# Five engine queues of a state-space mixer with a routed feed-forward network: new placement of every piece, with more order tables

### Which function is being tuned?

```python
x = x + mixer(layernorm(x)); x = x + ffn(layernorm(x))      # x: 32 sequences x 256 x 128, f32

def layernorm(x): return (x - mean) / sqrt(var + 1e-5)
def mixer(x):                                   # 256 channels, 16 states
    xc, z = split(x @ in_proj_w.T)
    u = causal_conv(xc, conv_w, taps=4) + conv_b
    dt = clip(sigmoid(u @ dt_w.T + dt_b), 1e-4, 1)
    B, C = u @ B_w.T, u @ C_w.T
    for t in tokens:                            # each channel and each state n
        state = exp(clip(dt * A[n], -5, 5)) * state + dt * B[n] * u + 1e-6
        y = sum_n(state * C[n]) + D * u
    return (y * silu(z)) @ out_w.T
def ffn(x):                                     # 8 experts, top 2, hidden 256
    shared = silu(x @ sg.T) * (x @ su.T) @ sd.T
    p, idx = top_k(sigmoid(x @ router_w.T + bias), 2); p = p / sum(p)
    return shared + sum_over_top2(p * expert[idx](x))
```

### What does the change do?

Each engine gets ten order tables in place of three: one for each of steps -1, 0, 1 and 2, one for even and one for odd steps from 3 to 13, one each for 14, 15 and 16, and one for the later ones. All pieces stand in new orders; the counts of each name in a step, and so the slots, stay. The sum of variance and epsilon moves from GpSimd to VectorE; GpSimd no longer negates the mean but subtracts it. The constant 1e-6 of ScalarE's two state-input pieces becomes an immediate of Copy instead of a tile added by Identity. The rings of xn2 and xn2T keep their 4 places under names. In the diff the tables are cut to those of the steady stretch for PE and DVE.

```diff
-PE_SLOTS = (
-    "U h U G N i0 yb0 G G", "i1 X X h xnT i0 i1 yb1 h", "N i0 U u0 i1 v0 G U i0", "N N h i1 op N i0 X X",
-    "i1 h u1 X v1 X i0 i1 xn2T", "h logit i0 dt0 U f0 G U N", "i1 G G U dt1 f1 N h U", "X X N i0 i1 i0 h G U",
-    "i1 N bc N h i0 N G G", "i1 U z0 i0 G U i1 N X", "z1 X h i0 U cT h X G", "X i1 i0 X G rank U N h",
-    "i1 wT0 N X G wT1 i0 N U", "U h G i1 X i0 N i1 G", "X h U h h i0 i1")
-DVE_SLOTS = (
-    "stats1 P P P s0 s1 s0 t0 t1 yd0", "t0 C s1 t1 yd1 s0 C Q t0 Q", "Q Q s1 s0 t1 t0 C s1 P s0",
-    "t1 P C t0 x1 C C Q s1 stats2", "t1 s0 P s1 t0 t1 s0 s1 lg t0", "Q s0 t1 r C r t0 r s1 s0",
-    "P Q t1 s1 Q t0 r t1 r P", "r P C s0 r s1 r t0 P r", "t1 Q r s0 r s1 r C t0 r", "C t1 r s0 C P r s1 r t0",
-    "t1 s0 P P t0 C s1 r r C", "r r r P Q r r r s0 r", "Q r Q r Q t1 s1 r P Q", "t0 s0 t1 r t0 s1 C s0 t1 s1",
-    "Q C t0 t1 P C Q")
...
-PE_FIRST = (
-    "U X xnT G i0 i1 G u0 i0 N h", "v0 u1 v1 dt0 i1 U G X f0 U i0", "G dt1 U f1 h h U bc N N N",
...
-PE_LAST = (
-    "X G N X X", "h U yb0 yb1 G", "U op N G U", "N G xn2T N logit", "U X N X rank", "G U U N X", "G N G X U",
...
+PE_ORDER = (
+    ("G i0 xnT i1 X u0 v0 i0 G X u1 U i1 i1 G N N i0 X U v1 U U X N U N dt0 N h i1 N h N i0 i1 i1 G X G",
...
+    ("h U G X i0 N yb0 N G U i1 U h i0 i1 xnT G X yb1 i0 h G G u0 X i1 v0 U op N i0 N i0 N X h X i1 u1",
+     "v1 i1 i0 h U xn2T i1 h N i0 U U N logit h N i0 dt0 i1 f0 G G dt1 i1 f1 i0 h X i1 i0 U U X X h X N",
+     "bc G h U X i1 G i0 z0 N G i1 U X G z1 h i0 cT i1 N N G i1 X i0 U rank N U wT0 U h G h G wT1 X i0 G",
+     "h X i1 i0 G h X i1 X U i0 U h N N N i1",),
+    ("i0 h G N yb0 G G i1 N U U xnT N h U i0 N rank yb1 i1 i0 u0 v0 X i1 U i0 op i1 h u1 h v1 X i1 h i0",
+     "i0 xn2T N logit N X U X i1 i0 G dt0 i0 X N i1 X X U G U f0 h X G G h i1 dt1 i0 N f1 X h i1 U G U G",
+     "N U h i0 bc G G i1 z0 i0 U N X h N i1 i0 z1 U U i1 N h cT h X U X N G N N wT0 X h i1 i0 i0 X wT1 U",
+     "i1 G N G G i0 h X i1 U i0 X h G i1 h",),
...
+DVE_ORDER = (
+    ("t0 P P s0 Q P s0 s1 t0 s0 C t0 s0 Q C t0 t0 C Q C t1 s1 t0 C t1 Q Q s1 t1 P P s0 Q s1 P s1 P t0 t1",
...
+    ("C P Q s0 stats1 t0 Q Q s1 s0 t1 yd0 t0 s1 C t1 P C s0 yd1 s1 P t0 s0 t1 s1 P Q P t0 C t1 x1 s0",
+     "stats2 t0 s1 s0 t1 s1 P C t0 Q Q t1 s0 C s1 Q t0 lg s0 t1 t0 s1 s0 Q t1 t0 Q r Q s1 s0 r t1 P P C",
+     "P r C r t0 r r s1 r s0 t1 t0 s1 r C s0 r s1 r t1 r Q t0 r t1 r C Q s0 r s1 Q P r P P r P r r r P r",
+     "r C r r C r r C C r Q r C t0 s0 t1 C t0 s1 s0 t1 s1 t0 t1 s0 s1 Q r Q t0 r t1 P P",),
+    ("C C s0 P C r C stats1 s1 t0 Q r r s0 yd0 t1 s1 t0 t1 yd1 s0 s1 t0 Q t1 s0 s1 t0 s0 C P t1 x1 s1 Q",
+     "r Q C stats2 t0 t1 Q P P r P s0 r Q s1 r P t0 t1 s0 lg t0 C s1 r s0 t1 r Q s1 t0 t1 C r s0 s1 r t0",
+     "P s0 t1 P Q r P r t0 s1 s0 Q s1 t1 t0 t1 s0 Q r C r Q s1 t0 P t1 s0 C P P s1 r C r r r P r r C t0",
+     "t1 C P r s0 C s1 t0 Q P Q C s0 C Q Q t1 t0 r s1 s0 r Q t1 s1 r P t0 r r r r t1",),
...
@@ -290,10 +386,15 @@
             return b, g - gs[0]
 
 
-def in_turn(tables, k):
+def phase(k):
+
+    return k + 1 if k < 3 else 4 + k % 2 if k < GROUPS - 2 else min(k - GROUPS + 8, 9)
+
+
+def in_turn(orders, k):
 
     seen = {}
-    for line in tables[0 if k < 0 else 1 if k < GROUPS else 2]:
+    for line in orders[phase(k)]:
         for name in line.split():
             yield name, NS * k + seen.get(name, 0)
             seen[name] = seen.get(name, 0) + 1
...
-        eps = sb("eps", [P, 1])
-        nm1 = sb("nm1", [P, CHUNKS])
-        nm2 = sb("nm2", [P, CHUNKS])
...
-            def layer_norm(g, dst, src, mv, rs, nm, mv_done, stepped, done):
-
-                pool.wait_ge(mv_done, CHUNKS * (g + 1))
-                pool.tensor_scalar(rs[:], mv[:, :, 1], LN_EPS, 1.0, ALU.add, ALU.mult).then_inc(stepped, 1)
-                pool.tensor_scalar(nm[:], mv[:, :, 0], -1.0, 0.0, ALU.mult, ALU.add).then_inc(stepped, 1)
-                pool.wait_ge(stepped, 3 * g + 2)
-                pool.tensor_tensor(rs[:], rs[:], neg_half[:], ALU.pow).then_inc(stepped, 1)
-                pool.wait_ge(stepped, 3 * g + 3)
+            def layer_norm(g, dst, src, mv, rs, ve_done, powed, done):
+
+                pool.wait_ge(ve_done, g + 1)
+                pool.tensor_tensor(rs[:], rs[:], neg_half[:], ALU.pow).then_inc(powed, 1)
+                pool.wait_ge(powed, g + 1)
                 for c in range(CHUNKS):
-                    op = pool.tensor_scalar(dst[:, c], src[:, c], nm[:, c:c + 1], rs[:, c:c + 1],
-                                            ALU.add, ALU.mult)
+                    op = pool.tensor_scalar(dst[:, c], src[:, c], mv[:, c, 0:1], rs[:, c:c + 1],
+                                            ALU.subtract, ALU.mult)
                 op.then_inc(done, 1)
 
             pool.memset(neg_half[:], -0.5).then_inc(consts, 1)
-            pool.memset(eps[:], STATE_EPS).then_inc(eps_set, 1)
             pool.wait_ge(consts, 2)
-            layer_norm(0, xn, x_sb[:, 0], mv1, rs1, nm1, ln1_mv, ln1_step, xn_ready)
+            layer_norm(0, xn, x_sb[:, 0], mv1, rs1, ln1_var, ln1_pow, xn_ready)
             pool.memset(ysel[:], 0.0).then_inc(zeros_set, 1)
...
-                    op = act.activation(dBT[:, j % DBT_RING, c], wT[:, g % 2, c], ACT.Identity,
-                                        scale=bcT[:, g % 2, 0, c, n:n + 1], bias=eps[:])
+                    op = act.activation(dBT[:, j % DBT_RING, c], wT[:, g % 2, c], ACT.Copy,
+                                        scale=bcT[:, g % 2, 0, c, n:n + 1], bias=STATE_EPS)
                 op.then_inc(dbt_by_act, 1)
...
-                act.activation(input_bank(j, half)[:], rows[:, half * TOK:(half + 1) * TOK], ACT.Identity,
-                               bias=eps[:]).then_inc(db_by_act, 1)
+                act.activation(input_bank(j, half)[:], rows[:, half * TOK:(half + 1) * TOK], ACT.Copy,
+                               bias=STATE_EPS).then_inc(db_by_act, 1)
...
-            def norm_stats(g, src, mv, stats_done, mv_done):
+            def norm_stats(g, src, mv, rs, stats_done, mv_done, ve_done):
                 for c in range(CHUNKS):
                     dve.bn_stats(stats[:, c], src[:, c]).then_inc(stats_done, 1)
                 dve.wait_ge(stats_done, CHUNKS * (g + 1))
                 for c in range(CHUNKS):
                     dve.bn_aggr(mv[:, c], stats[:, c]).then_inc(mv_done, 1)
+                dve.wait_ge(mv_done, CHUNKS * (g + 1))
+                dve.tensor_scalar(rs[:], mv[:, :, 1], LN_EPS, None, ALU.add).then_inc(ve_done, 1)
 
             dve.wait_ge(x_loaded[0], 16)
-            norm_stats(0, x_sb[:, 0], mv1, ln1_stats, ln1_mv)
+            norm_stats(0, x_sb[:, 0], mv1, rs1, ln1_stats, ln1_mv, ln1_var)
             dve.wait_ge(a_ready, 1)
             dve.tensor_reduce(amin[:], A_sb[:].rearrange("p h n -> p (h n)"), AX.X, ALU.min).then_inc(amin_ready, 1)
             dve.wait_ge(amin_in_psum, 1)
-                for name, u in in_turn((DVE_FIRST, DVE_SLOTS, DVE_LAST), k):
+                for name, u in in_turn(DVE_ORDER, k):
```

More of the change, by code:

```diff
@@ L65 @@
 X1_RING = 6
+XN2_RING = 4
+XN2T_RING = 4
 ROUTE_RING = 5
@@ L68 @@
 ROUTE_STEPS = 26
-PE_SLOTS = (
[4 rows of a table removed]
-DVE_SLOTS = (
[5 rows of a table removed]
-ACT_SLOTS = (
[4 rows of a table removed]
[L89 to L92, removed]
[3 rows of a table removed]
-PE_FIRST = (
[4 rows of a table removed]
-DVE_FIRST = (
[4 rows of a table removed]
-ACT_FIRST = (
[4 rows of a table removed]
[L112 to L115, removed]
[3 rows of a table removed]
-PE_LAST = (
-    "X G N X X", "h U yb0 yb1 G", "U op N G U", "N G xn2T N logit", "U X N X rank", "G U U N X", "G N G X U",
[L121 to L134, removed]
+PE_ORDER = (
[36 rows of a table added]
+)
+DVE_ORDER = (
[35 rows of a table added]
+)
+ACT_ORDER = (
[35 rows of a table added]
+)
+POOL_ORDER = (
[18 rows of a table added]
+)
+SP_ORDER = (
[22 rows of a table added]
+)
 MISC_STAGE = {"xnT": 1, "u0": 1, "u1": 1, "dt0": 1, "dt1": 1, "bc": 1, "z0": 1, "z1": 1,
@@ L305, in misc_order @@
     for k in STEPS:
-        for name, u in in_turn((PE_FIRST, PE_SLOTS, PE_LAST), k):
+        for name, u in in_turn(PE_ORDER, k):
             if name in MISC_STAGE:
@@ L430, in build @@
         rs2 = sb("rs2", [P, CHUNKS])
-        nm2 = sb("nm2", [P, CHUNKS])
-        xn2 = sb("xn2", [P, 4, CHUNKS, DM])
-        xn2T = sb("xn2T", [P, 4, TOK])
+        xn2 = sb("xn2", [P, XN2_RING, CHUNKS, DM])
+        xn2T = sb("xn2T", [P, XN2T_RING, TOK])
         stage = dA[:].rearrange("p n h t -> p (n h t)")
@@ L523, in build @@
         ident_ready = sem("ident_ready")
-        eps_set = sem("eps_set")
         tri_set = sem("tri_set")
@@ L538, in build @@
         ln1_mv = sem("ln1_mv")
-        ln1_step = sem("ln1_step")
+        ln1_var = sem("ln1_var")
+        ln1_pow = sem("ln1_pow")
         xn_ready = sem("xn_ready")
@@ L561, in build @@
         ln2_mv = sem("ln2_mv")
-        ln2_step = sem("ln2_step")
+        ln2_var = sem("ln2_var")
```

(34 more changed lines are left out.)

### What did one profiled run look like?

How to read it: one execution, slowest core, us unless ns; L and a number is a source line. 1 busy time by engine, 2 the same in 40 slices (tenths; PEclk the granted TensorE clock), 3 DMA queues, 4 the chain that set the end, 5 groups by cost and what they waited for, 6 DMA issues and landing times.

```text
span 1291.5 us, 25659 instructions
## 1 busy us (share of the span) xinstructions
PE 1137.6 (88%) x8213; PEld 968.9 (75%) x8213; DVE 1119.6 (87%) x1788; ACT 958.3 (74%) x1510; POOL 905.7 (70%) x1242
## 2 busy tenths in 40 slices
PE   7879887899998999989999899989999898688893
PEld 4566666687887878787887788787887888677793
DVE  1899999999999799989999799989999899886432
ACT  4886766698978888887888788887888789664331
POOL 4656565866488885887688885887778885765554
PEclk9899999999999999989999999999999899989997
DMA  6433332366546665466655766465655666647874
GB/s 195 115 93 97 87 90 85 103 213 200 169 141 169 206 202 167 117 205 198 171 158 161 214 177 191 117 200 173 197 160 173 171 200 188 195 150 230 281 237 131
DMA packets 159896, 217.15 MB, mean 168 GB/s; under 512 B 15376, under 2 KB 90000, under 8 KB 159760
## 3 DMA queue, kind: packets, MB, share of 16 engines
q1 hardware_dynamic: 146672, 196.26, 50.8%
q0 software_dynamic: 8192, 16.79, 4.4%
q10 hardware_dynamic: 4896, 2.43, 0.6%
HBM read 186.26 MB, written 29.16 MB: 167 GB/s over the span
## 4 chain that ended last, share of the span: by engine, by line
PE 39%; DVE 25%; POOL 14%; issue 12%; ACT 9%; DMA 1%; POOLq 0%; DVEq 0%; SPq 0%; ACTq 0%
DVE p_db L1368 12%; PE p_y L1132 7%; DVE h L1379 7%; PE p_db L1116 6%; PE p_misc L1141 5%; POOL ysel L864 5%; PE p_gu L1292 4%; ACT dA L943 3%; POOL dBT L816 3%; PE p_gu L1283 3%; PE p_gu L1304 2%; PE p_misc L1178 2%; PE p_misc L1196 2%; PE p_misc L1152 2%; POOL xs_dram L850 1%
## 5 line engine op out<-in xcount | busy, mean ns | idle before, releaser
L1368 DVE TENSOR_TENSOR_SCAN p_db<-dA,p_db 128x512 f32<-128x512 f32 x512 | 608.1, 1213 | 57.2 <-PE p_db L1116 51.9
L1379 DVE TENSOR_TENSOR h<-p_db,c_wide 128x512 f32<-128x512 f32 x512 | 336.1, 677 | 6.0 <-issue 3.4
L943 ACT ACTIVATE dA<-dt_sb,A_sb 128x510 f32<-128x510 f32 x512 | 330.4, 709 | 10.6 <-DVE p_db L1368 9.9
L816 POOL TENSOR_SCALAR dBT<-wT,bcT 128x256 f32<-128x256 f32 x512 | 245.6, 480 | 86.7 <-ACT wT L981 25.5
L1116 PE MATMUL p_db<-ident,dBT 128*128 128x128 f32 x1536 | 232.8, 280 | 62.6 <-DVE h L1379 51.9
L1132 PE MATMUL p_y<-ident,h 128*128 128x128 f32 x2048 | 270.6, 278 | 3.8 <-DVE h L1379 3.8
L1116 PEld LDWEIGHTS p_db<-ident,dBT 128*128 128x128 f32 x1536 | 181.0, 144 | 117.3 <-issue 94.0
L1132 PEld LDWEIGHTS p_y<-ident,h 128*128 128x128 f32 x2048 | 237.6, 144 | 24.8 <-issue 15.1
L850 POOL DMA_INDIRECT xs_dram<-xn,slot x128 | 126.9, 992 | 127.1 <-DVE slot L1475 87.8
L864 POOL DMA_INDIRECT ysel<-ys_dram,slot x128 | 123.7, 967 | 57.2 <-issue 33.6
L805 POOL TENSOR_TENSOR dBT<-w_sb,b_wide 128x1024 f32<-128x1024 f32 x64 | 151.4, 2365 | 11.0 <-ACT p_db L1018 8.2
(11 more groups left out here) (211 smaller groups left out, 1604.4 us busy)
## 6 DMA issues: line engine op xcount, KB each, us to landing
c_wide<-rows_dram SPq DMA_DIRECT2D x256, 256.0 KB, 3.7
wring<-w_moe_dram SPq DMA_DIRECT2D x169, 384.0 KB, 4.0
b_wide<-rows_dram SPq DMA_DIRECT2D x64, 256.0 KB, 4.3
xt<-xs_dram SPq DMA_DIRECT2D x41, 256.0 KB, 4.2
ys_dram<-yo SPq DMA_DIRECT2D x34, 256.0 KB, 2.6
dA<-w_moe_dram SPq DMA_DIRECT2D x12, 384.0 KB, 5.0
x_sb<-x_dram SPq DMA_DIRECT2D x16, 256.0 KB, 4.2
out_dram<-x SPq DMA_DIRECT2D x15, 256.0 KB, 3.5
```

The lines of the kernel that those rows point to most:

```text
L816: op = pool.tensor_scalar(dBT[:, j % DBT_RING, c], wT[:, g % 2, c], bcT[:, g % 2, 0, c, n:n + 1], STATE_EPS, ALU.mult, ALU.add)
L943: act.activation(dst[:, :, 1:], src[:, :, 1:], ACT.Exp, scale=A_sb[:, half, n:n + 1]).then_inc(exp_done, 1)
L1368: dve.tensor_tensor_scan(input_bank(j, half)[:], dA[:, j % DA_RING, half], input_bank(j, half)[:], 0.0, ALU.mult, ALU.add).then_inc(scan_d ...
L1379: dve.tensor_tensor(h[:, j % H_RING, half], input_bank(j, half)[:], c_wide[:, j % C_RING], ALU.mult).then_inc(times_c, 1)
```

### How fast was the old version?

| | |
|---|---|
| median of 3 runs | 1296.89 us (1294.37 to 1297.47) |
| span of the profiled execution | 1291.5 us |
| PE (TensorE) busy | 1137.6 us, 88% |
| DVE (VectorE) busy | 1119.6 us, 87% |
| ACT (ScalarE) busy | 958.3 us, 74% |
| POOL (GpSimd) busy | 905.7 us, 70% |
| DVE scans | 608.1 us, 512 of 1213 ns |

### What happened to the run time?

The kernel now needs 0.85% more time.

The changed kernel took 1303.92 us (median of 7 runs, 1301.26 to 1311.63) against 1297.12 us (7 runs too, 1292.62 to 1299.64) before: a ratio of 1.0085, 95% interval 1.0056 to 1.0115; the two medians alone give 1.0052. It is slower by under 1%, and clear of noise. The profiled execution's span is 1301.7 us against 1291.5.

What follows compares the result with a forecast made beforehand. The prediction took VectorE to set the pace, with TensorE almost as full. From 1296.9 us it took 24 for steady even/odd orders and 6 for the ends, added 5 for the norm: 1272 us, range 1252 to 1298.

Steps and rivals of the forecast that it cites:

- the direction of the orders: All order tables: the new orders make the kernel faster, 24 us in the steady stretch and 6 us at the ends.
- the sum: Whole kernel: 1296.9 - 24 - 6 + 5 = 1272 us, from steady orders, end orders and the norm's VectorE operation.
- what the norm loses on GpSimd (two small operations) and gains on VectorE (one): Each norm: GpSimd loses two small operations, VectorE gains one as small as the 156 ns aggregate, 5 us at most.
- VectorE sets the pace: Steady stretch: VectorE is busy 137.77 of 147.8 us per two steps; orders can win only its idle 10 us.
- a price of at most 5 us: VectorE's added norm operation, as small as the 156 ns aggregate: 32 of them cost 5 us at most.
- 24 us from separate even and odd tables: Steady stretch, 236 to 1123 us: six pairs of steps, 4 us back in each, 24 us.
- 6 from those of the ends: Start and tail: VectorE has idle time, 32 us of the first 90; new tables there win 6 us.
- The stall that the prediction named: One step of two: w_sb late, TensorE stands 3.6 us before its transposes, VectorE's scan then waits 5.0 us.
- 4 us a pair: Each steady pair of steps: even and odd tables put GpSimd's products where they are ready, 4 us back.
- ScalarE's pieces about as long: ScalarE's pieces with the immediate constant: about as long as before, no term in the sum.
- The rival: Even or odd table: a piece ahead of its input stalls 2.5 us per pair, nothing won, 1312 us; slower given 0.14.

### Why the prediction of a faster kernel was wrong

The prediction was 1272 us; 1304 us were measured. The main cause: GpSimd's normalising operation, written with subtract in place of add of a negated mean, takes 786 ns in place of 445, four to a norm and 32 norms. With only that form taken back, everything else new, the kernel took 1261.5 us, 42 us less. So the direction of the orders was right, and what made the kernel slower is the one operation that the sum did not hold.

**The norm.** The prediction counted what the norm loses on GpSimd (two small operations) and gains on VectorE (one), and its sum had no term for the four large ones, whose shape and count did not change. That step failed. The operation had changed its ALU function and the place of its scalar. A run with subtract in the first norm, the mean read from adjacent places, and add in the second, the mean read from every second place, measured 784 and 440 ns: it is the function. Its added work is 4 x 0.341 x 32 = 44 us of GpSimd's time, less 6.4 us for the negation that it saved; GpSimd's busy time was 937.4 us against 899.8 with add. The span of the profiled executions grew by 41.9 us, 1259.8 to 1301.7.

**Why time of an engine with 72% busy reaches the end.** The prediction said that VectorE sets the pace, because it is busy 137.77 of 147.8 us in a pair of steps. It has the least slack on average; it does not follow that another engine's time is free. GpSimd's norm stands in a queue that is full there: in each of the ten steady steps between 374 and 1054 us of the changed kernel it began the first norm's power function under 0.1 us after the piece before it. In one of them it issues gathers, makes the state inputs and begins the power function 0.07 us after them. TensorE has the transposes of xn next in its fixed order and stands 2.63 us, the transposes that VectorE's yz needs stand behind them, and VectorE stands 3.26 us. With add, in the same step, these are 1.41 and 2.04 us. Over the span VectorE's wait for yz was 46.1 us against 21.9, and its wait for the router's logit, behind the second norm, 11.1 against 2.9. With subtract in the first norm alone the kernel took 1288.3 us: 27 us of the 42 are the first norm's, about 1.7 us a step where its operations lose 1.36, and the rest is the second's. With the new norm alone in the old orders (subtract, and epsilon on VectorE) the kernel took 1325.4 us, 31 us more than before; in the new orders the same two edits to the norm took it from 1273.4 to 1303.9 us, 30.5 more. So the cost does not hang on where the new orders put the norm.

**Why 42 us for 38 us of work.** A part is likely TensorE's clock. Steps 7 to 9 and steps 11 to 14, in the changed kernel and then with add (columns: window, length, busy us of TensorE, its weight loads, VectorE, ScalarE, GpSimd; clock; DMA):

```profile
522.20:743.10 220.90, 201.32 (x1482) 172.13 (x1481) 203.88 (x317) 167.27 (x275) 180.11 (x213) 1.00 0.55 166
822.10:1125.80 303.70, 278.44 (x2030) 239.65 (x2029) 275.24 (x441) 227.25 (x371) 240.00 (x287) 0.98 0.57 172
```

```profile
503.20:716.20 213.00, 201.53 (x1482) 172.27 (x1481) 203.79 (x318) 167.50 (x276) 173.09 (x219) 1.00 0.56 173
795.50:1085.70 290.20, 272.08 (x2030) 233.23 (x2029) 275.25 (x441) 226.80 (x371) 230.65 (x295) 1.00 0.57 180
```

GpSimd has 2.3 us more to do a step in both stretches. Where the clock is full in both kernels, a step is 2.6 us longer; where the changed kernel's clock is 0.98, a step is 3.4 us longer. In each of the steps 11 to 14 the changed kernel's clock fell to 0.50, which is 1.2 of 2.4 GHz, within 1 us of the end of TensorE's wait for xn. After the one that ended at 907.49 us it was 0.50 from 908.4 to 911.6, and the transposes that yz needs took 1.06 us, where they took 0.61 at full clock at 606.75:

```profile
907.49 0.63 PE L1267 MATMUL p_misc<-ident,xn 128*128 128x128 f32 x4 [2.63 <-POOL xn L842]
...
909.32 1.06 PE L1257 MATMUL p_misc<-ident,yT 128*128 128x128 f32 x4
```

Waits of 2.6 to 3.1 us at the same place in steps 7 to 9 were followed by no fall, so the wait alone does not decide it. No run holds the clock fixed, so its share is read from these rows and not shown by an experiment.

**Epsilon on VectorE.** The prediction gave it a price of at most 5 us, from the 156 ns of an aggregate. The added operation took 262 ns on average, 8.4 us in all, in the changed kernel, and 295 ns, 9.4 us, in the one with add. But it takes an operation out of GpSimd's part ahead of xn: with the orders and the constant new and the norm whole on GpSimd the kernel took 1273.4 us, with epsilon on VectorE 1261.5. The move of 9.4 us to the busiest engine won 12 us (10 by the ratios), where the prediction had a loss; GpSimd's busy time fell by 9.4 us (909.2 to 899.8), and VectorE's wait for yz from 35.7 to 21.9. The same misreading, with the opposite sign.

**The orders.** The prediction had 24 us from separate even and odd tables and 6 from those of the ends; the orders alone took 1276.2 us against 1294.2, which is 18 (ratio 0.9874, 0.9853 to 0.9895). The sizes were misplaced. The stall that the prediction named, TensorE before the transposes of w_sb with VectorE's scan behind it, did go: TensorE's wait fell from 18.6 us over the span to one wait of 0.4, and VectorE's wait for the inputs' transposes fell from 51.9 us to 32.1. But its wait for yz rose from 11.6 us to 29.2, and nine steady steps won only 6.9 us (664.2 to 657.3), where 4 us a pair had been counted. The last two steps of the scans, which have tables of their own, won 13.0 us (163.7 to 150.7), more than the nine steady ones, and all of it in the last of the two (90.2 to 72.9, against 73.5 to 77.8 in the one ahead of it); no run gave them their tables alone. TensorE's clock, 0.98 and 0.97 in these two stretches before and 1.00 in both after, is in these numbers too. The start lost 3.4 us, the tail won 1.6.

**What the waits don't show.** VectorE's busy time itself fell, from 1119.6 to 1108.6 us with the orders alone. The router's comparisons (hit) and products (key) read two tensors of SBUF, the on-chip memory; their mean times, before and with the new orders alone:

```profile
L1438 DVE TENSOR_TENSOR hit<-key,win 128x64 f32<-128x64 f32 x14 | 13.1, 935 | 0.0
...
L1433 DVE TENSOR_TENSOR key<-key,rank 128x64 f32<-128x64 f32 x14 | 6.8, 485 | 0.0
```

```profile
L1532 DVE TENSOR_TENSOR key<-key,rank 128x64 f32<-128x64 f32 x14 | 4.3, 309 | 0.0
...
L1537 DVE TENSOR_TENSOR hit<-key,win 128x64 f32<-128x64 f32 x14 | 3.1, 223 | 0.0
```

In the kernel before, one of them began while GpSimd's product dBT of 2.36 us ran (480.44 to 482.80 us) and ended 0.07 us behind it:

```profile
480.44 2.36 POOL L805 TENSOR_TENSOR dBT<-w_sb,b_wide 128x1024 f32<-128x1024 f32 x1 [0.19 <-ACT p_db L1018]
```

```profile
481.53 1.34 DVE L1438 TENSOR_TENSOR hit<-key,win 128x64 f32<-128x64 f32 x1
```

Eleven of the 14 comparisons began inside that product in the kernel before and took 0.84 to 1.49 us; with the new orders none did, and these two groups give 12.5 us of busy time back (19.9 to 7.4). How much of it reached the end was not tried. The Trainium skill, "SBUF — State Buffer", section "SBUF: two separate sides", says that VectorE with two SBUF inputs and a GpSimd operation that reads SBUF take one pair of ports by an exclusive lock, for the whole instruction. The trace agrees: 1.34 us in place of 0.22, ended by the end of GpSimd's operation. The busy row hid a wait, and the prediction took VectorE's 137.77 us in a pair of steps as work; by the four such operations there that took 0.36 to 1.34 us in place of 0.21, some 2.5 us of it was waiting (an estimate).

**The constant.** The prediction had ScalarE's pieces about as long. They fell from 589 to 498 ns and from 684 to 594 when Identity with a tile for the constant became Copy with an immediate. The Trainium skill, "ScalarE: Activation LUTs", section "What ACT_TABLE_LOAD costs", has about 93 ns for each operand that is a pointer; the trace agrees with 91 and 90 ns. In the old orders it was worth nothing (1295.9 us, ratio 1.0008, 0.9989 to 1.0026), which agrees with a sum that had no term for it; on top of the new orders it took 1276.2 to 1273.4 us, where the intervals touch.

**The rival.** The way to a slower kernel that the prediction named was a piece placed ahead of its input in the new tables. That is not what made it slower: the tables alone took 1276.2 us, 1.3% less than the kernel before, though VectorE's longer wait for yz is a cost of that kind inside them.

What stays open: how much of the first norm's 1.7 us a step, where its operations lose 1.36, is the clock's. The second norm's 1.0 us a step is net of the two small operations a step, 0.2 us each, that the kernel with subtract in the first norm alone has besides; if they count in full, it is 1.4 (an estimate).

### What carries over to other kernels?

Before a rewrite of an operation counts as free, compare all that it changes, the ALU function too: on GpSimd one function in place of another took 1.8 times as long on the same tile. With in-order queues that feed each other, ask of each engine what stands directly behind its work in the others' orders; an engine 72% busy passed on 42 us for 38 us of added work, and taking 9 us from it won 10 to 12, though the busiest engine got 9 more. When several edits come together, time each alone before judging any: here -18 us (orders), about 0 (constant) and +31 (norm) were inside a change that showed +0.85%.

### What did the runs show of the hardware that I had not expected?

GpSimd's tensor-scalar operation on 128x128 f32 with two scalars from tiles: add then multiply 440 to 448 ns, subtract then multiply 784 to 789 ns, whether the scalar is read from adjacent places or every second one. VectorE's 128x64 comparison of two SBUF tensors took 201 to 219 ns in the 43 cases, over all the kernels, in which GpSimd ran nothing beside it, and 0.84 to 1.49 us in the eleven of the kernel before that began inside GpSimd's product. A fall of TensorE's granted clock from 1.00 to 0.50 after a wait made its transposes take 1.06 us in place of 0.61.
